# Soft-MoE dispatch in a batch of 12 tiles and one of 4, combine weights behind the first experts, outputs ahead of the next hidden layer, column halves alternated

## The diff under test

- The final Mamba normalisation, the residual and the unit factors are done for tiles 0 to 11 and then for 12 to 15, in place of 8 and 8. The statistics of the first 12 come before the sums of the last output stage. The bias is added to `h` by GpSimd at the start of the kernel instead of at the end of the Mamba; `phi` is normalised inside the end of the Mamba loop; the unit vectors are written by ScalarE instead of VectorE.
- The masking of the dispatch weights, and that of the combine weights, handles four tiles in one instruction. `xs` is copied out of PSUM by ScalarE.
- The combine logits, softmax and blocks move behind the first expert group's hidden layer, and their turns into steps 2 to 5 of the expert loop.
- In step g of the expert loop, TensorE computes the second layer of group g-2 ahead of the first layer of group g, and ScalarE keeps that order.
- In three places (narrow key, value and receptance products, attention scores, attention context) the matmuls of the two column halves alternate.
- The constants of this stage are placed elsewhere in SBUF, and are loaded and made early.

```diff
--- before.py
+++ after.py
@@ -74,6 +74,7 @@
 OUT_DVE = tuple(2 * UNITS + k for k in (9, 11, 12, 13))
 WKV = ((0, 0), (0, 1), (1, 0), (1, 1), (0, 2), (0, 3))
 A_UNIT = (0, 1, 4, 5)
+FIRST, LAST = range(0, NT - TQ), range(NT - TQ, NT)
 B_UNIT = 2
 GAPPED = QI * (TOKENS + 1)
 LATE_TURN_PE, LATE_TURN_ACT = (1, 4), (4, 7)
...
@@ -636,11 +645,6 @@
 
             sp.wait_ge(gated, 3 * STAGES)
             s_wo.wait_filled(sp, TQ * STAGES - 1)
-            load("gb", g_row, a["ln_g"].partition_broadcast(TILE))
-            load("gb", b_row, a["ln_b"].partition_broadcast(TILE))
-
-            load("soft", phiT, a["phi"])
-            load("soft", scale_b, a["scale"].partition_broadcast(NE))
             for g in range(NG + 1):
                 if g < NG:
                     b, four = g % 2, slice(EG * g, EG * g + EG)
...
@@ -731,6 +735,22 @@
             own.step(pool.memset(act_c[:, 1:2], ATANH[0][1]))
             own.then(pool.memset(act_c[:, 2:3], ATANH[1][1]))
             pool.memset(ones[:, :], 1.0).then_inc(const_ready, 1)
...
+                               pattern=[[-1, 128]], channel_multiplier=32).then_inc(const_ready, 1)
+            pool.wait_ge(loaded["gb"], 32)
+            for i in range(NT):
+                pool.wait_ge(xh_ready, i + 1)
+                pool.tensor_tensor(h[:, i, :], h[:, i, :], b_row, ALU.add).then_inc(hb_ready, 1)
 
             for at in SCHEDULE:
                 if 0 <= at < LOOPED:
...
@@ -763,26 +783,7 @@
                     pool.tensor_tensor(du[:, s % 2], dt[:, s % 2], xconv[:, s % 2], ALU.mult)\
                         .then_inc(du_ready, 1)
 
-            pool.wait_ge(loaded["gb"], 32)
-            for i in range(NT):
-                pool.tensor_tensor(hb[:, i, :], h[:, i, :], b_row, ALU.add).then_inc(hb_ready, 1)
-
-            pool.wait_ge(mamba_out, NT)
-            own.then(pool.memset(mask2, 1.0))
-
...
@@ -1007,19 +1008,26 @@
 
             for c in range(2):
                 copy_out(s_phi, c, phin[:, c, :], bank(s_phi.banks[c][0], CH, 0, NE))
-            for i in range(8):
-                q, c = divmod(i, 2)
-                copy_out(s_xnT, i, xnT[:, c, quarter(q)], bank(s_xnT.banks[i][0], CH, 0, QT))
+            def unit_tiles(tiles):
+
+                for i in tiles:
+                    act.wait_ge(xn_factor, 1 if i in FIRST else 2)
+                    act.activation(xn[:, i, :], h[:, i, :], ACT.Identity, bias=nmean[:, i:i + 1],
+                                   scale=rs_tmp[:, 0, i:i + 1]).then_inc(xn_ready, 1)
+                for i in range(tiles.start // 2, tiles.stop // 2):
+                    q, c = divmod(i, 2)
+                    copy_out(s_xnT, i, xnT[:, c, quarter(q)], bank(s_xnT.banks[i][0], CH, 0, QT))
+
+            unit_tiles(FIRST)
+            unit_tiles(LAST)
             for q in range(NQ):
                 s_dl.wait_taken(act, q)
                 v = dlog[:, 8 * q:8 * q + 8, :]
                 act.activation(v, v, ACT.Exp).then_inc(dexp, 1)
-            for k in range(2):
-                s_cl.wait_taken(act, k)
-                v = clog[:, 8 * k:8 * k + 8, :]
-                act.activation(v, v, ACT.Exp).then_inc(cexp, 1)
-            for i in range(NT):
-                copy_out(s_cT, i, cT[:, i, :], bank(s_cT.banks[i][0], 128, 0, TILE))
+            for i in range(12):
+                grp, c = divmod(i, 3)
+                src = bank(s_xs.banks[i][0], 128, 0, 256).rearrange("p (i n) -> p i n", n=NE // 2)
+                copy_out(s_xs, i, xsT[:, c, :, 8 * grp:8 * grp + 8].rearrange("p n i -> p i n"), src)
 
             def expert_out(g):
 
...
@@ -1034,6 +1042,11 @@
                             .then_inc(ys_stored[g % 2], 16)
 
             for g in range(NG + 1):
+                if g >= 2:
+                    expert_out(g - 2)
+                if 2 <= g < 2 + NQ:
+                    copy_out(s_cT, g - 2, cT[:, TQ * (g - 2):TQ * (g - 1), :].rearrange("p t n -> p (t n)"),
+                             bank(s_cT.banks[g - 2][0], 128, 0, QT))
                 if g < NG:
                     for k in range(2):
                         if g >= 2 and k == 0:
@@ -1041,8 +1054,11 @@
                         i = 2 * g + k
                         copy_out(s_h1, i, hid_e[:, g % 2, k * QH:(k + 1) * QH],
                                  bank(s_h1.banks[i][0], 128, 0, QH), ACT.Gelu)
-                if g >= 2:
-                    expert_out(g - 2)
+                if g == 0:
+                    for k in range(2):
+                        s_cl.wait_taken(act, k)
+                        v = clog[:, 8 * k:8 * k + 8, :]
+                        act.activation(v, v, ACT.Exp).then_inc(cexp, 1)
             expert_out(NG - 1)
 
             act.wait_ge(loaded["rw"], 16 * RW_LOADS)
...
@@ -1285,7 +1301,29 @@
                 dve.tensor_tensor_scan(hbuf[:, at % SLOTS, :][:, way], dA[:, way], hbuf[:, at % SLOTS, :][:, way],
                                        0.0, ALU.mult, ALU.add).then_inc(scanned, 1)
 
+            def mamba_sum(s, t):
+
+                i, tile = TQ * s + t, TQ * (s // 2) + t
+                if s % 2 == 1:
+                    s_wo.wait_taken(dve, i - TQ)
+                s_wo.wait_filled(dve, i)
+                TT(xh[:, tile, :], xh[:, tile, :], bank(s_wo.banks[i][0], TILE, 0, D), ALU.add)\
+                    .then_inc(s_wo.taken["dve"], 1)
+
+            def unit_phi():
+
+                dve.wait_ge(loaded["soft"], 32)
+                own.then(TT(phi_sq, phiT, phiT, ALU.mult))
+                own.then(dve.tensor_reduce(phi_n[:, 0:1], phi_sq, AX.X, ALU.add))
+                rsqrt(phi_n[:, 1:2], phi_n[:, 0:1], phi_n[:, 2:3])
+                own.then(TT(phi_n[:, 3:4], phi_n[:, 0:1], phi_n[:, 1:2], ALU.mult))
+                own.then(TS(phi_n[:, 3:4], phi_n[:, 3:4], 1e-12, None, ALU.max))
+                own.then(dve.reciprocal(phi_n[:, 4:5], phi_n[:, 3:4]))
+                TS(phiT, phiT, phi_n[:, 4:5], scale_b[:, 0:1], ALU.mult, ALU.mult).then_inc(phi_ready, 1)
+
             for at in SCHEDULE:
+                if at == LOOPED:
+                    unit_phi()
                 if 0 <= at + 1 < LOOPED:
                     times_B(at + 1)
                 if 0 <= at < LOOPED:
...
@@ -1307,40 +1345,35 @@
                     STT(dt[:, s % 2], g_t, ATANH[1][0], dt[:, s % 2], ALU.add, ALU.mult).then_inc(l_ready, 1)
                 for t in range(TQ):
                     s = due(at, OUT_DVE[t])
-                    if s is not None:
-                        i, tile = TQ * s + t, TQ * (s // 2) + t
-                        if s % 2 == 1:
-                            s_wo.wait_taken(dve, i - TQ)
-                        s_wo.wait_filled(dve, i)
-                        TT(xh[:, tile, :], xh[:, tile, :], bank(s_wo.banks[i][0], TILE, 0, D), ALU.add)\
-                            .then_inc(s_wo.taken["dve"], 1)
-
-            for k in range(2):
-                norm_stats(xh, k, lambda i: s_wo.wait_taken(dve, out_item(i)))
-                dve.wait_ge(loaded["gb"], 32)
-                for i in range(8 * k, 8 * k + 8):
+                    if s is not None and s < STAGES - 1:
+                        mamba_sum(s, t)
+
+            def joined(tiles):
+
+                for i in tiles:
                     own.step(STT(zln[:, i, :], xh[:, i, :], mv[:, i, 0:1], g_row, ALU.subtract, ALU.mult))
                 own.wait()
-                for i in range(8 * k, 8 * k + 8):
-                    dve.wait_ge(hb_ready, i + 1)
-                    STT(h[:, i, :], zln[:, i, :], rstd[:, i:i + 1], hb[:, i, :], ALU.mult, ALU.add)\
+                for i in tiles:
+                    STT(h[:, i, :], zln[:, i, :], rstd[:, i:i + 1], h[:, i, :], ALU.mult, ALU.add)\
                         .then_inc(mamba_out, 1)
 
-
-            dve.wait_ge(loaded["soft"], 32)
-            own.then(TT(phi_sq, phiT, phiT, ALU.mult))
-            own.then(dve.tensor_reduce(phi_n[:, 0:1], phi_sq, AX.X, ALU.add))
-            rsqrt(phi_n[:, 1:2], phi_n[:, 0:1], phi_n[:, 2:3])
-            own.then(TT(phi_n[:, 3:4], phi_n[:, 0:1], phi_n[:, 1:2], ALU.mult))
-            own.then(TS(phi_n[:, 3:4], phi_n[:, 3:4], 1e-12, None, ALU.max))
-            own.then(dve.reciprocal(phi_n[:, 4:5], phi_n[:, 3:4]))
-            TS(phiT, phiT, phi_n[:, 4:5], scale_b[:, 0:1], ALU.mult, ALU.mult).then_inc(phi_ready, 1)
-            for k in range(2):
-                ks = slice(8 * k, 8 * k + 8)
-                norm_stats(h, k, lambda i: dve.wait_ge(mamba_out, i + 1), (float(D), 0.0))
+            def unit_factors(tiles):
+
+                ks = slice(tiles.start, tiles.stop)
+                norm_stats(h, tiles, lambda i: dve.wait_ge(mamba_out, i + 1), (float(D), 0.0))
                 own.then(STT(rs_tmp[:, 0, ks], rs[:, 0, ks], 1e12, rs[:, 1, ks], ALU.mult, ALU.min))
-                for i in range(8 * k, 8 * k + 8):
-                    normalise(xn, h, i, rs_tmp[:, 0, :]).then_inc(xn_ready, 1)
```

(211 more changed lines are left out.)

61 lines of the change are left out of this document (25 added, 36 removed).

## The program it belongs to

```python
h = h + mamba_both_ways_then_layernorm(layernorm(h))       # ..., (h - mu) * rsqrt(var + eps) * ln_g + ln_b
# soft mixture of experts, x = layernorm(h)
xn = l2norm(x, axis=2)
phin = scale * l2norm(phi, axis=0)
logits = einsum('bmd,dn->bmn', xn, phin)
d = softmax(logits, axis=1)            # dispatch, over an image's 49 tokens
c = softmax(logits, axis=2)            # combine, over the 64 experts
xs = einsum('bmd,bmn->bnd', xn, d)
hid = gelu(einsum('bnd,ndh->bnh', xs, w1) + b1)            # w1: 64 x 192 x 768
ys = einsum('bnh,nhd->bnd', hid, w2) + b2                  # w2: 64 x 768 x 192
h = h + einsum('bnd,bmn->bmd', ys, c)
h = h + rwkv(layernorm(h))
h = h + attention_and_top2_moe(layernorm(h))
```

## Baseline

| | |
|---|---|
| time, median of 3 | 1626.8 us (1625.43 to 1631.97) |
| profiled execution | 1629.42 us, span 1627.7 us |
| busy, share of the span | PE 85%, PEld 48%, DVE 57%, ACT 41%, POOL 34% |
| granted TensorE clock, mean | 0.914 of full speed |
| chain that ended last, by engine | PE 51%, DVE 19%, issue 10%, DMA 7%, POOL 7%, ACT 4% |
| expert weights in that chain | DMA arena<-in_e_b 6% |
| DMA | 151.96 MB, mean 93 GB/s over the span |

### Its profile

One profiled execution on the slowest core, in us unless ns is written; L12 is line 12 of the kernel. 1 busy time (PEld: TensorE's weight loads), 2 busy tenths in 40 slices (PEclk: granted clock), 3 DMA queues, 4 the chain that ended last, 5 costly groups with the idle time before them and its releaser, 6 DMA issues.

```text
span 1627.7 us, 18506 instructions
## 1 busy us (share of the span) xinstructions
PE 1376.7 (85%) x6708; PEld 787.7 (48%) x6708; DVE 926.4 (57%) x1532; ACT 659.2 (41%) x1180; POOL 552.2 (34%) x401
## 2 busy tenths in 40 slices
PE   6888899898988876158867875998999999999998
PEld 6544444454544433144333333555776667454444
DVE  2169999999999999872000104884644652221122
ACT  2567767576776743011000101763144241323211
POOL 0068888878888887200000001000113401000000
PEclk9889999999999989667887986999999999989999
DMA  6132240413314030404788874000010000121100
GB/s 184 38 123 71 89 154 17 149 51 111 108 52 158 27 134 1 180 1 175 277 333 338 313 296 99 0 1 0 1 35 1 2 1 1 35 80 35 34 1 30
DMA packets 41333, 151.96 MB, mean 93 GB/s; under 512 B 10364, under 2 KB 17659, under 8 KB 37020
## 3 DMA queue, kind: packets, MB, share of 16 engines
q1 hardware_dynamic: 37148, 149.21, 26.0%
q10 hardware_dynamic: 4096, 1.58, 0.4%
HBM read 147.56 MB, written 1.63 MB: 92 GB/s over the span
## 4 chain that ended last, share of the span: by engine, by line
PE 51%; DVE 19%; issue 10%; DMA 7%; POOL 7%; ACT 4%; SPq 1%; ACTq 1%; DVEq 0%; POOLq 0%
PE ps L1644 49%; DVE arena L1285 6%; DMA arena<-in_e_b 6%; DVE arena L1274 5%; POOL arena L742 4%; ACT arena L854 2%; POOL arena L763 1%; DVE stats L1225 1%; PE ps L1653 1%; SPq L600 1%; POOL arena L751 1%; ACTq L1033 1%; DMA arena<-in_patches 1%; POOL arena L747 1%; DVE arena L1527 1%
## 5 line engine op out<-in xcount | busy, mean ns | idle before, releaser
L1644 PE MATMUL ps<-arena 128*98 128x192 f32 (+14 forms) x5260 | 986.6, 430 | 132.3 <-DMA arena<-in_e_b 45.3
L1644 PEld LDWEIGHTS ps<-arena 128*98 128x98 f32 (+12 forms) x5260 | 554.9, 157 | 535.4 <-issue 297.0
L1644 PE MATMUL ps<-arena,ident 128*128 128x392 f32 x900 | 355.9, 525 | 55.6 <-POOL arena L742 47.2
L742 POOL TENSOR_TENSOR arena<-arena 128x784 f32<-128x784 f32 x192 | 360.9, 1893 | 87.3 <-DVE arena L1285 86.7
L1285 DVE TENSOR_TENSOR_SCAN arena<-ps,arena 128x784 f32<-128x784 f32 x192 | 342.5, 1784 | 0.4 <-ACT ps L901 0.4
L854 ACT ACTIVATE arena<-ps 128x392 f32<-128x392 f32 (+10 forms) x271 | 123.3, 471 | 388.2 <-PE ps L1644 290.7
L1644 PEld LDWEIGHTS ps<-arena,ident 128*128 128x128 f32 x900 | 171.0, 199 | 212.2 <-POOL arena L742 88.9
L901 ACT ACTIVATE ps<-arena 128x384 f32<-128x384 f32 x384 | 208.3, 576 | 131.7 <-DVE arena L1285 130.9
L854 ACT ACTIVATE arena<-ps,arena 128x392 f32<-128x392 f32 (+2 forms) x194 | 105.0, 601 | 234.7 <-PE ps L1644 148.1
L1274 DVE TENSOR_TENSOR arena<-ps,arena 128x784 f32<-128x784 f32 x192 | 184.0, 959 | 7.4 <-ACT ps L916 7.1
L1395 DVE COPY arena<-ps 128x384 f32<-128x384 f32 x32 | 16.4, 554 | 205.4 <-PE ps L1841 205.4
(11 more groups left out here) (175 smaller groups left out, 847.0 us busy)
## 6 DMA issues: line engine op xcount, KB each, us to landing
arena<-in_e_w SPq DMA_DIRECT2D x32, 2304.0 KB
arena<-bc_rows SPq DMA_DIRECT2D x128, 392.0 KB, 4.7
arena<-in_patches SPq DMA_DIRECT2D x4, 1176.0 KB, 12.7
arena<-comb_rows SPq DMA_DIRECT2D x1, 3136.0 KB, 10.7
arena<-in_mlp_w SPq DMA_DIRECT2D x5, 576.0 KB, 4.5
arena<-arena ACTq DMA_DIRECT2D x128, 12.0 KB, 8.3
arena<-in_mlp_w SPq DMA_DIRECT2D x5, 384.0 KB, 3.7
arena<-in_mlp_w SPq DMA_DIRECT2D x10, 192.0 KB, 4.2
```

Source lines behind the costliest of these rows:

```text
L742: pool.tensor_tensor(pair(hbuf[:, at % SLOTS, :]), pair(hbuf[:, at % SLOTS, :]), c_all[:, n:n + 2, :], ALU.mult).then_inc(times_c, 1)
L1644: return pe.matmul(dst, lhsT, rhs, start=first, stop=last)
```

## Timing with the edit

New time over old: 0.9524, so faster.

The kernel takes 1553.3 us (1549.81 to 1555.24) in place of 1629.4 us beside it in the same comparison: ratio 0.9524, 95% interval 0.9495 to 0.9552. The forecast was 1551 us. The profiled execution has a span of 1553.5 us, 74.2 us less than the 1627.7 us of before.

A forecast was written before the change was run, and what follows sets the result against it. VectorE in series with TensorE was taken to bound the way to the experts, and waits for loads the expert loop. Terms 32 + 37 + 11 = 80 us, less 4 us for seams, gave 1551 us, 8 times in 10 between 1528 and 1578.

The forecast's parts named there:

- The way to the first experts: Between the Mamba's last output and the first expert matmul: 32 us less, expert matmuls starting near 716 us.
- the combine weights: Ahead of the first expert matmul: combine softmax, blocks and turns leave the stretch, about 13 us.
- The masks: Ahead of the first expert matmul: 32 masking instructions made into 8, about 6 us saved.
- The phi work: Ahead of the first expert matmul: the phi work leaves that stretch, about 4 us.
- the batches, the bias and the unit vectors: Ahead of the experts: 4-tile second batch, bias and unit vectors on other engines save some 9 us more.
- The expert loop: Expert loop: outputs first keep the load queue filled; two groups take 25 us, not 30.6; 37 us over 14 groups.
- The halves: Attention and narrow key and value products: alternating column halves saves 8 us and about 3 us.
- the three slots: Attention, narrow products: four half-width matmuls would take two slots in place of three, about 0.5 us per 2.73 us piece.
- The 4 us: Later stages: 4 us taken off the 80 us gain for waits at the seams.
- The way to the other side: Expert loop and attention: TensorE at low clock, ScalarE's copies stretch 16 steps by 6 us; 1640 us; slower: 0.01.

## Review

### Why the prediction was right, and where one of its steps was wrong

**The main cause.** The measured 4.8% comes from two places. Doing each group's second layer ahead of the next first layer in the expert loop is the larger: put alone into the kernel before, it took 40.9 us off 1627.0 us and brought the stage from the first expert matmul to the last second-layer one from 235.8 to 195.2 us. All other parts together are the rest: the changed kernel lies 32.8 us below that one (1553.3 against 1586.1 us), and its experts start at 715.3 us in place of 747.8 us. With the old loop order put back into the changed kernel it took 1599.1 us.

**The way to the first experts: right in the sum, not in each part.** The prediction rebuilt the stretch in front of the experts from the rows of before and forecast 32 us less, with the first expert matmul near 716 us. It came at 715.3 us. Of its parts, the combine weights were put at 13 us; with them moved back in front, the experts started 12.4 us later. The masks were put at 6 us: in that same kernel, which masks four tiles at a time, the two maskings with the turns among them take 6.8 us of the chain of waits, and 10.1 us before, so about 3 us. The phi work was put at 4 us and took 3.3 us of the chain before. That leaves some 14 us for the batches, the bias and the unit vectors, put at 9 us. Of these only the batches were tried by themselves, and 8 and 8 in place of 12 and 4 cost 3.6 us at the first expert matmul. So masks too large and the last part too small made up for each other.

**The expert loop: the mechanism right, the size low.** The forecast was that two groups take 25 us instead of 30.6 us, as a second-layer buffer would be released before TensorE waits for the next first-layer load, and the queue would never run dry: 37 us (38 us by its own 6.3 us a load). Measured were 41.5 us between the marks in the changed kernel and 40.6 us with the order changed alone. DMA ran at 0.82 of its time and 317 GB/s in the old loop and at 1.01 and 397 GB/s in the new one. The term was small by 4 us, and two errors went against each other. It took 375 GB/s from one stretch of the old loop, 6.3 us a load, where the filled queue gave 397 GB/s, 5.9 us a load. From the first load issued in the loop to the last, 28 loads or 14 groups later, it took 214.1 us before and 168.0 us after, which is 30.6 and 24.0 us for two groups, and 46 us in all. But the two ends of the stage, which the term left out, took 4.6 us more than before. The Trainium skill (DMA: Bandwidth & Descriptors, Measured) has 425 GB/s for 16 MB loads issued from GpSimd by one core with its neighbour idle; the 2304 KB loads here, issued by SyncE, ran at 397 GB/s.

In the old order a chain of loads and matmuls was closed in itself. At the end of a step, when its second layer was done, two loads went out together: the second-layer weights for the next step and the first-layer weights for the step after that. They took 14.8 us, were followed by 14.4 us of matmuls, and only then did the next pair of that chain go out. A second pair went out 9 us behind the first. Four loads are 23.7 us of work for the queue and a round took 30.6 us, so the queue was empty for a fifth of the time, and TensorE waited about 7 us once a round. SyncE issues in the order of the program, so the first-layer load stood some 4 us behind a released buffer; whether another order of the issues alone would have helped was not run.

**The halves: wrong.** The prediction said that alternating the column halves lets four half-width matmuls take two slots in place of three, and gave 8 us to attention and 3 us to the narrow products. Alone in the kernel before, this change gave a ratio of 1.0004 (0.9987 to 1.0022). The failed step is the three slots: in the trace of the kernel before, the matmuls of the second half start within 14 ns of those of the first, although the program has both of the first half ahead of them. They took two slots already. The narrow products ran in pairs too, at most 58 ns apart. The score records are equal in both orders, 19.3 us busy at 423 ns each. The small context matmuls did fall from 1.23 to 0.89 us a step, but a step of attention went on taking 6.0 us. The Trainium skill (TensorE: Matmul & The Clock Gate, The mechanism) has matmuls start and end strictly in program order; by that rule the three slots would have stood, and the records here differ from it: the measurement decides.

**Why the sum still fits.** 32 + 37 + 11 with 4 us taken off made 76 us of gain; 32.6 + 41.5 + 0.2, less 0.1, are the 74.2 us measured between the profiled executions. The 4 us were for later stages that wait at the seams, and no such loss is seen: from the first mix matmul to the end it took 631.8 us before and 631.5 us after. The 11 us that never came were made up by the loop's 4 us more and by these 4 us, and that is luck. A forecast that lands 2 us from the result is no proof of each term.

**The way to the other side did not come.** It had TensorE stay at the low clock and become the limit, with ScalarE's copies 6 us slower a step, for 1640 us (16 times 6 us on top of its 1551 us would be 1647 us). The granted clock in the loop rose from 0.80 to 0.95, after TensorE's idle time between steps had shrunk. No run changed the clock alone, so its share is an estimate. With the clock of the old loop, where one first layer of two took 10.7 us and the other 5.9 us, TensorE had 23.8 us of work for two groups, about as much as the loads (23.7 us): without the 7 us wait it would have just kept up. On the other hand, the old order with every first layer at 5.9 us would have come to about 26 us for two groups instead of 30.6 us. So the wait and the low clock behind it were in good part one loss, and the new order took away both. Once the loads ran without a gap they put a floor of 11.9 us under a step: with the order changed alone, at a clock of 0.92, the 28 loads of the loop took 168.5 us from issue to issue, against 168.0 us at 0.95.

### What to carry to other kernels

- In a pipelined loop over double-buffered loads, write down for each load what its buffer's release waits for. If that lies behind a wait for another load, the queue runs dry in every round although every buffer is in turn; the work that only needs old data goes first. Look at the issue times too: loads went out here in two pairs within 10 us and then not for 20 us. DMA share below 1 with TensorE waiting for DMA in the same stretch is the sign.
- A wait in the chain can be free. Moving VectorE's statistics ahead of the sums delayed TensorE's last Mamba outputs by 6.5 us, and undoing it moved the experts' start by 0.6 us, since VectorE had the same work either way.
- Before pricing a reordering of matmuls on different array columns, look at their start times in the trace of before: the overlap may be there already.

### What the runs showed of the hardware

- Matmuls on two disjoint column halves, issued as two for one half and then two for the other, start in pairs at most 14 ns apart (fp32, 294 columns streamed; two records each); alternating them in the program changed nothing (ratio 1.0004). With six matmuls for one half and then six for the other (32 columns streamed) the overlap was only partial: the second half began 0.49 us after the first, and alternating took the 24 records from 1.23 to 0.89 us.
- Loads of 2304 KB, kept in the queue without a gap, ran at 397 GB/s over 170 us.
- The same matmuls follow the granted clock: the first expert group's first layer took 5.9 us at a mean of 1.00 (kernel before), 7.6 us at 0.77 (changed kernel), 9.2 us at 0.63 (batches of 8 and 8) and 10.8 us at 0.53 (last sums ahead of the statistics).
